# A transformer block with two attentions: the order of work between bursts of scores, held loads, and fewer products of zeros

## The chip, the cores and the metric

The kernel runs on the 8 cores of one Trainium2 chip. Each core takes 4 of the 32 batches, and the cores exchange nothing. The metric is device time in microseconds (us) of the slowest core. A core has a matrix engine (TensorE, PE; its weight loads are PEld), VectorE (DVE), ScalarE (ACT), GpSimd (POOL), and SyncE (SP), which here only issues DMAs. Each engine runs its own list of instructions in order and waits on semaphores that the others raise.

## The reference

For each batch of 128 tokens and 128 features, in float32 (16 heads of 8 features):

```
x = rmsnorm(tokens, attn_norm_w)
scale, shift = split(modulation @ film_w.T + film_b)
x = x * (1 + 0.1 * tanh(scale)) + shift
q, k, v = split(x @ qkv_w.T + qkv_b);  q, k = rope(q), rope(k)
tokens = tokens + attention(q, k, v, mask) @ out_w.T + out_b
cq = rmsnorm(tokens, sq_norm_w) @ wq.T + bq         # second attention
ck, cv = from rmsnorm(seq_tokens, s_norm_w)
update = (attention(cq, ck, cv, mask) @ mha_out_w.T + mha_out_b) * valid
tokens = tokens + sigmoid([tokens, update] @ gate_w.T + gate_b) * update
h = rmsnorm(tokens, ffn_norm_w);  g, val = split(h @ gu_w.T + gu_b)
return tokens + silu(g) * val @ down_w.T + down_b
```

Attention divides the scores by sqrt(8), masks padded keys and takes a softmax. Weights, biases and norms are random numbers.

## The kernel before

**Units and bursts.** A core has 8 units of attention: units 0 to 3 are the first attention of its batches 0 to 3, units 4 to 7 the second. The scores of a unit are computed twice. Pass a gives scores by query, of which VectorE takes the maximum of each head (`maxima`, line 796, 4 heads in one instruction, so 4 of them per unit). GpSimd splits the maxima into two bf16 parts (`split_tops`, lines 556 and 558), TensorE turns them (`turn_tops`, line 324), ScalarE copies them (`keep_top`, line 662). Pass b gives the scores transposed, with the turned maxima subtracted, and ScalarE takes the exponents (`exps`, line 656, also 4 per unit). TensorE weighs the values with them (`weigh(n, 0)` and `weigh(n, 1)`, line 339, half the heads each), and VectorE divides by the sums and turns the result (`divide`, lines 804 to 814). TensorE's work on scores is cut into 17 bursts, k = 0 to 16. A burst computes half of pass a of one unit together with half of pass b of the unit before it (lines 294 to 315). Two banks of PSUM take pass a and two take pass b, so a burst waits for the maxima and exponents of the burst before it. From burst 7 on, pass a of odd bursts begins a unit of the second attention and needs the cross query of that batch, copied by head.

**Pauses.** Between two bursts, TensorE does everything else, in an order written out by hand (the loop over `BURSTS`, once per engine). The pause after an even burst k is that of n = (k - 4) / 2, the pause after an odd one that of n = (k - 3) / 2. Before the change the order was as follows.

- TensorE, even: the output product of unit n (`out_product`), the cross query of batch n - 1 (`dense("cq")`), later the hidden units and the gate of the last part. Odd: `weigh(n, 0)`, `turn_tops`, the mean of squares of t1 (`mean_square`, line 360, key "ss2"), a down product of the last part, the mean of squares of t2 ("ss3"), `weigh(n, 1)`, then the roots turned into columns (`turn_root`, line 366).
- ScalarE, even: the two exponents, `square_2` (the square of t1, line 671), then `cross_heads`, four copies of the cross query by head (line 648), and later tanh of hidden units and gate. Odd: `square_3`, two exponents, `keep_top`, the copies of the means (`mean_of`, line 667).
- VectorE, even: `keep_norm2` (the normed tokens for the cross query, line 826), `keep_norm3`, `divide`, two maxima, `keep_t1` (t1 is the token sum after the first attention, line 821). Odd: `keep_t2`, two maxima.
- GpSimd: for each unit, first the root of an earlier mean (`root_of`, line 510), then `split_tops`; the bias rows of the hidden units are split before unit 4 (`split_gu`).

**Banks.** Everything but scores and weighing goes through three banks of PSUM (`ps_g`). `take` picks the one that was used longest ago, and waits until the readers of what it held are done.

**Start.** SP issues the loads one after the other: two halves of the tokens with the film's weights (line 488) between them, the identity, the q and k weights, the tables of the rotation, the v weights (line 493), then the side tokens, the middle weights and x by feature (lines 494 to 496). TensorE multiplies zeros (`warm_up`, line 229; each product has 512 columns) around the film's product: 7 before it, 6 after it, 3 ahead of the values, and 8 ahead of burst 0. It turns the normed tokens of a pair of batches ("xm", line 244), ScalarE applies the film to them (line 626), TensorE projects q and k of batches 0 and 1 (`rotated`, line 253, 8 products of 4 pieces in all), turns the second pair, and computes the values (line 259).

Of the kernel before, what the change touches and what calls it, by code (L numbers as in the profile page):

```python
# [54 lines left out]
WARM_0, WARM_1, WARM_2, WARM_3 = 7, 6, 3, 8  # L55
# [12 lines left out]
def build(nc, x_tok, x_feat, side_tok, mask, tables, cols, w_early, w_mid, w_late, gu_rows, out):  # L68
    with ExitStack() as ctx:
# [138 lines left out]
        def _(pe):  # L208
# [191 lines left out]
            for p in range(PAIRS):  # L400
                pe.wait_ge(x_normed, p + 1)
                turn(("xm", p), x_n, p * PB, PB, PB)
                if p == 0:
                    rotated(0)
                    rotated(1)
            warm_up(WARM_2)
            pe.wait_ge(wv_s, 16)
            taken(pe, ("xm", 1))
            values("v", xm, we[:, W_V, :])
            warm_up(WARM_3)  # L410
            for k in range(BURSTS):
                burst(k)
                half, even = divmod(k, 2)[0], k % 2 == 0
                if not even:
                    n = (k - 3) // 2
                    if n >= 0:
                        weigh(n, 0)
                    turn_tops(half)
                    if 1 <= n <= NB:
                        pe.wait_ge(sq2_set, n)  # L420
                        mean_square(("ss2", n - 1), sq2[:, of(n - 1)])
# [5 lines left out]
                    if n >= 5:  # L427
                        pe.wait_ge(sq3_set, n - 4)
                        mean_square(("ss3", n - 5), sq3[:, of(n - 5)])
                    if n >= 0:  # L430
                        weigh(n, 1)
                    if 1 <= n <= NB:
                        turn_root(("r2", n - 1), 2, n - 1)
# [3 lines left out]
                n = (k - 4) // 2  # L437
                if k == 0:
# [7 lines left out]
                if 0 <= n < NB:  # L446
                    out_product(n)
                if 1 <= n <= NB:
                    taken(pe, ("r2", n - 1))
                    dense(("cq", n - 1), wm[:, W_CQ, :], norm2[:, of(n - 1)], HT)  # L450
# [12 lines left out]
                if n >= 4:  # L463
                    gate_product(n - 4)
            weigh(7, 0)
            weigh(7, 1)
            a_over[0] = True
            pe.wait_ge(sq3_set, 3)
            mean_square(("ss3", 2), sq3[:, of(2)])
# [16 lines left out]
        def _(sp):  # L486
# [6 lines left out]
            sp.dma_start(we[:, W_V:, :], w_early[:, W_V:, :]).then_inc(wv_s, 16)  # L493
            sp.dma_start(s_in[:, :, :], side_tok).then_inc(s_in_s, 16)
# [12 lines left out]
        def _(pool):  # L507
# [89 lines left out]
            for n in range(2, UNITS):  # L597
                if n == 4:
                    split_gu()
                if 3 <= n <= 6:  # L600
                    root_of(("ss2", n - 3), 2, n - 3)
                if n == UNITS - 1:
                    root_of(("ss3", 0), 3, 0)
                split_tops(n)
                if n >= 6:
                    biased_t2(n - 6)
            root_of(("ss3", 1), 3, 1)
# [407 lines left out]
```

## Time and profile before

| | |
|---|---|
| runs | 122.79 us median of 3 (122.64 to 124.45) |
| the profiled execution | 122.87 us |
| its span on the slowest core (core 3) | 121.1 us |
| spans of the eight cores | 117.9 to 121.1 us |
| TensorE / weight loads | 90.8 us (75%) / 69.8 us (58%) |
| VectorE, ScalarE, GpSimd | 51.2 us (42%), 50.3 us (42%), 25.1 us (21%) |
| mean granted clock of TensorE, by core | 0.873 to 0.913 |

The span runs from the first to the last instruction of one core; the time of the execution also holds what lies around it. Busy shares are averages over the span. The granted clock is the share of TensorE's full clock that was granted: 1.00 is 2.4 GHz, 0.5 is 1.2 GHz, and a value between them for a stretch is a mix of both. A stretch of the start before the first record of the clock shows 1.00. All times below count from the first instruction of core 3.

### The profile page before, as it was taken

How to read it: one execution, taken by the hardware profiler on the slowest of the kernel's cores; microseconds unless marked ns; L12 is line 12 of the kernel's file. 1: busy time of each engine (PE TensorE's matmuls, PEld its weight loads, DVE VectorE, ACT ScalarE, POOL GpSimd, SP SyncE). 2: the span in 40 equal slices, each digit the busy share in tenths (PEclk: the TensorE clock that was granted, in tenths of full speed). 3: DMA queues.
4: the chain of work that ended last, by engine and by line, in shares of the span. 5: the costliest groups of instructions: out<-in, count | busy, mean ns of one | idle time of the engine just before them, and what ended most of it. 6: DMA issues, size and time to landing. Idle time of an engine off the chain costs nothing.

```text
span 121.1 us, 2738 instructions; the slowest of 8 cores (117.9 to 121.1 us)
## 1 busy us (share of the span) xinstructions
PE 90.8 (75%) x1122; PEld 69.8 (58%) x1122; DVE 51.2 (42%) x134; ACT 50.3 (42%) x130; POOL 25.1 (21%) x59
## 2 busy tenths in 40 slices
PE   5457999959989746992982899498698929844872
PEld 2033976749758535581751668476587827643661
DVE  0043270965655481272445427145543244432140
ACT  4236057073586355427427423762452543040010
POOL 6302033099301128101011010111111001211000
PEclk9999999995999998559589755959999985999689
DMA  2285000000270000000000000000000000000000
GB/s 72 41 284 192 0 0 0 5 3 0 33 299 13 5 0 0 5 0 0 5 0 0 0 8 0 0 0 5 0 0 22 5 0 0 27 0 0 22 0 22
DMA packets 2484, 3.24 MB, mean 27 GB/s; under 512 B 412, under 2 KB 1820, under 8 KB 2472
## 3 DMA queue, kind: packets, MB, share of 16 engines
q1 hardware_dynamic: 2184, 2.99, 7.8%
q8 instruction: 9, 0.15, 0.5%
q10 hardware_dynamic: 288, 0.08, 0.5%
q14 instruction: 3, 0.02, 0.1%
HBM read 2.80 MB, written 0.26 MB: 25 GB/s over the span
## 4 chain that ended last, share of the span: by engine, by line
PE 44%; issue 20%; DVE 14%; ACT 8%; POOL 6%; DMA 5%; POOLq 1%; SPq 0%; ACTq 0%; DVEq 0%
PE ps_a L309 6%; DVE top L796 6%; DMA we<-w_early 5%; PE ps_g L253 5%; PE ps_b L229 4%; PE ps_o L339 4%; PE ps_a L385 3%; POOL rt L510 3%; PE ps_a L294 3%; PE ps_g L385 2%; PE ps_g L264 2%; PE ps_g L366 2%; ACT probs L656 2%; PE ps_g L392 2%; PE ps_b L315 2%
## 5 line engine op out<-in xcount | busy, mean ns | idle before, releaser
L796 DVE TENSOR_REDUCE top<-ps_a 128x4 f32<-128x512 f32 x30 | 19.2, 679 | 19.0 <-PE ps_a L309 14.9
L656 ACT ACTIVATE probs<-ps_b 128x512 f32<-128x512 f32 x30 | 16.6, 594 | 24.2 <-PE ps_b L315 21.9
L309 PE MATMUL ps_a<-keys,by_head 32*128 32x128 f32 x240 | 18.8, 298 | 0.0
L315 PE MATMUL ps_b<-by_head,keys 32*128 32x128 f32 x240 | 18.3, 298 | 0.0
L309 PEld LDWEIGHTS ps_a<-keys,by_head 32*128 32x128 f32 x240 | 18.1, 209 | 0.3
L315 PEld LDWEIGHTS ps_b<-by_head,keys 32*128 32x128 f32 x240 | 17.9, 210 | 0.0
L339 PE MATMUL ps_o<-probs,v_pad 128*32 128x128 f32 x256 | 14.3, 365 | 0.2 <-ACT probs L656 0.2
L294 PE MATMUL ps_a<-ones_mask,pick 32*128 32x512 bf16 x30 | 7.0, 412 | 9.4 <-ACT by_head L648 4.8
L229 PE MATMUL ps_b<-warm 128*128 128x512 bf16 x24 | 9.1, 537 | 1.3 <-POOL warm L560 1.3
L339 PEld LDWEIGHTS ps_o<-probs,v_pad 128*32 128x32 f32 x256 | 8.4, 141 | 2.7 <-ACT probs L656 1.0
L510 POOL TENSOR_TENSOR rt<-ms,minus_half 128x1 f32<-128x1 f32 x8 | 4.5, 566 | 24.1 <-ACT ms L667 24.1
L294 PEld LDWEIGHTS ps_a<-ones_mask,pick 32*128 32x128 bf16 x30 | 1.7, 92 | 12.7 <-issue 7.9
L556 POOL CAST top_part<-top 128x16 bf16<-128x16 f32 x8 | 2.0, 254 | 29.0 <-DVE top L796 29.0
L253 PE MATMUL ps_g<-xm,we 128*128 128x128 f32 x32 | 7.0, 397 | 0.7 <-ACT xm L626 0.7
L253 PEld LDWEIGHTS ps_g<-xm,we 128*128 128x128 f32 x32 | 6.2, 295 | 1.4 <-issue 1.3
L304 PE MATMUL ps_b<-top_t,ones_mask 32*128 32x512 bf16 x30 | 6.3, 414 | 0.0
L648 ACT ACTIVATE by_head<-ps_g,cq_bias,col 128x128 f32<-128x128 f32 x16 | 6.0, 456 | 0.0
L392 PE MATMUL ps_g<-hid,wl 128*128 128x128 f32 x24 | 3.4, 283 | 3.5 <-DVE hid L849 3.5
L229 PEld LDWEIGHTS ps_b<-warm 128*128 128x128 bf16 x24 | 3.0, 134 | 4.9 <-issue 2.8
L536 POOL TENSOR_TENSOR t_bias<-t,col 128x128 f32<-128x128 f32 x4 | 1.6, 398 | 19.4 <-DVE t L834 19.4
L385 PEld LDWEIGHTS ps_g<-norm,wl 128*128 128x128 f32 x40 | 5.2, 192 | 0.7 <-DVE norm L839 0.6
L385 PE MATMUL ps_g<-norm,wl 128*128 128x128 f32 x40 | 5.4, 277 | 0.2 <-DVE norm L839 0.2
(142 smaller groups left out, 158.7 us busy)
## 6 DMA issues: line engine op xcount, KB each, us to landing
wl<-w_late SPq DMA_DIRECT2D x1, 960.0 KB, 7.2
x_in<-x_tok SPq DMA_DIRECT2D x2, 128.0 KB, 4.4
we<-w_early SPq DMA_DIRECT2D x1, 256.0 KB, 6.4
s_in<-side_tok SPq DMA_DIRECT2D x1, 256.0 KB, 6.3
wm<-w_mid SPq DMA_DIRECT2D x1, 256.0 KB, 6.4
x_t<-x_feat SPq DMA_DIRECT2D x1, 256.0 KB, 6.6
out<-result SPq DMA_DIRECT2D x4, 64.0 KB, 1.6
we<-w_early SPq DMA_DIRECT2D x1, 128.0 KB, 6.2
```

The source lines that it names most:

```text
L229: pe.matmul(ps_b[k % 2][:, :], warm[:, 0:128], warm[:, :], start=True, stop=True)
L253: mm = pe.matmul(to[:, of(i)], we[:, w, :], xm[:, of(b)], start=True, stop=True)
L294: pe.matmul(bank_of_a(n, j)[:, :].rearrange("q (h k) -> q h k", h=HT), pick[rows, :], ones_mask[rows, of(b)].unsqueeze(1).to_broadcast([QU ...
L304: pe.matmul(bank_of_b(n, j)[:, :], ones_mask[rows, of(b)], top_t[rows, n % 2, :], start=True, stop=False)
L309: mm = pe.matmul(bank_of_a(n, j)[:, of(h)], by_head[ph][rows, b, h, :], keys[ph][rows, of(b)], start=False, stop=h == HT - 1)
L315: mm = pe.matmul(bank_of_b(n, j)[:, of(h)], keys[ph][rows, of(b)], by_head[ph][rows, b, h, :], start=False, stop=h == HT - 1)
L339: mm = pe.matmul(ps_o[32 * c:32 * c + 32, u * 256:(u + 1) * 256].rearrange("p (b r q) -> p r b q", r=2, q=32)[:, r], v_pad[ph][:, b, at:at ...
L385: mm = pe.matmul(to[:, of(j)], wl[:, at + j, :], norm3[:, of(b)], start=False, stop=j == CH - 1)
L510: pool.tensor_tensor(rt[n][:, b:b + 1], ms[n][:, b:b + 1], minus_half[:, 0:1], ALU.pow).then_inc(root_set[n], 1)
L648: act.activation(by_head[CROSS][:, b, h, :], src[:, 0:S], ACT.Identity, bias=cq_bias[:, h:h + 1], scale=col[:, C_HEAD + h:C_HEAD + h + 1]) ...
L656: act.activation(probs[:, n % 2, j * HT * S:(j + 1) * HT * S], bank_of_b(n, j)[:, :], ACT.Exp, scale=SCALE).then_inc(exp_done, 1)
L796: dve.tensor_reduce(top[:, n, HT * j:HT * (j + 1)], bank_of_a(n, j)[:, :].rearrange("p (h k) -> p h k", h=HT), AX.X, ALU.max, negate=True) ...
```

## The change

Between bursts, the orders become these. TensorE, even: `out_product` first, later hidden units and gate, and as the last thing the mean of squares of t1 (ss2), with a wait for the square. Odd: first the turned root of norm 2, then the mean of squares of t2 (ss3) with its wait, `weigh(n, 0)`, `turn_tops`, the cross query (with a wait for norm2), `weigh(n, 1)`, the turned root of norm 3. After the last burst, ss3 moves between the two weighs of unit 7. ScalarE: `cross_heads` stands ahead of the exponents of the even pause, `square_2` ahead of the copy of the cross values, the copy of the ss2 mean at the head of the odd pause, and that of the ss3 mean between its two exponents. VectorE: t1 comes between the two maxima of the even pause, norm2 between those of the odd pause. GpSimd: `split_tops` comes ahead of the roots, the bias rows are split in the pass of unit 3, and root 3 of batch 0 one unit earlier.

At the start, the second pair of tokens is turned before the projections of q and k, the products of zeros become 9, 5, 0 and 3, and the wait for the copies of the second pair ahead of the values goes, as `take` now gives the values the bank that these copies read. SP waits for the q and k weights and for the tables before it issues the side tokens.

```diff
--- before.py
+++ after.py
@@ -52,7 +52,7 @@
 C_PICK = C_HEAD + HT
 C_REST, C_VB, C_CVB = C_PICK + 1, C_PICK + 2, C_PICK + 3
 N_C = C_CVB + 1
-WARM_0, WARM_1, WARM_2, WARM_3 = 7, 6, 3, 8
+WARM_0, WARM_1, WARM_2, WARM_3 = 9, 5, 0, 3
 I_EYE, I_COS, I_SIN = 0, 1, 2
 
 GU_G, GU_VAL, GU_ONES, N_GU = 0, D, 2 * D, 2 * D + CH * S
@@ -400,12 +400,9 @@
             for p in range(PAIRS):
                 pe.wait_ge(x_normed, p + 1)
                 turn(("xm", p), x_n, p * PB, PB, PB)
-                if p == 0:
-                    rotated(0)
-                    rotated(1)
-            warm_up(WARM_2)
+            rotated(0)
+            rotated(1)
             pe.wait_ge(wv_s, 16)
-            taken(pe, ("xm", 1))
             values("v", xm, we[:, W_V, :])
             warm_up(WARM_3)
             for k in range(BURSTS):
@@ -413,28 +410,30 @@
                 half, even = divmod(k, 2)[0], k % 2 == 0
                 if not even:
                     n = (k - 3) // 2
+                    if 1 <= n <= NB:
+                        turn_root(("r2", n - 1), 2, n - 1)
+                    if n >= 5:
+                        pe.wait_ge(sq3_set, n - 4)
+                        mean_square(("ss3", n - 5), sq3[:, of(n - 5)])
                     if n >= 0:
                         weigh(n, 0)
                     turn_tops(half)
-                    if 1 <= n <= NB:
-                        pe.wait_ge(sq2_set, n)
-                        mean_square(("ss2", n - 1), sq2[:, of(n - 1)])
                     if n == 0:
                         taken(pe, "side")
                         dense("ck", wm[:, W_CK, :], side_t[:, :])
                     if n >= 6:
                         down(n - 6)
-                    if n >= 5:
-                        pe.wait_ge(sq3_set, n - 4)
-                        mean_square(("ss3", n - 5), sq3[:, of(n - 5)])
+                    if 1 <= n <= NB:
+                        taken(pe, ("r2", n - 1))
+                        dense(("cq", n - 1), wm[:, W_CQ, :], norm2[:, of(n - 1)], HT)
                     if n >= 0:
                         weigh(n, 1)
-                    if 1 <= n <= NB:
-                        turn_root(("r2", n - 1), 2, n - 1)
                     if n >= 5:
                         turn_root(("r3", n - 5), 3, n - 5)
                     continue
                 n = (k - 4) // 2
+                if 0 <= n < NB:
+                    out_product(n)
                 if k == 0:
                     rotated(2)
                 if k == 2:
@@ -443,11 +442,6 @@
                     bias_product("ob", wm[:, W_OUT, :], C_VB)
                     pe.wait_ge(s_normed, 1)
                     turn("side", s_n, 0, NB, 1)
-                if 0 <= n < NB:
-                    out_product(n)
-                if 1 <= n <= NB:
-                    taken(pe, ("r2", n - 1))
-                    dense(("cq", n - 1), wm[:, W_CQ, :], norm2[:, of(n - 1)], HT)
                 if k == 4:
                     values("cv", side_t, wm[:, W_CV, :])
                 if k == 6:
@@ -462,11 +456,14 @@
                     hidden_units(n - 5, 1)
                 if n >= 4:
                     gate_product(n - 4)
+                if 0 <= n < NB:
+                    pe.wait_ge(sq2_set, n + 1)
+                    mean_square(("ss2", n), sq2[:, of(n)])
             weigh(7, 0)
+            pe.wait_ge(sq3_set, 3)
+            mean_square(("ss3", 2), sq3[:, of(2)])
             weigh(7, 1)
             a_over[0] = True
-            pe.wait_ge(sq3_set, 3)
-            mean_square(("ss3", 2), sq3[:, of(2)])
             down(1)
             turn_root(("r3", 2), 3, 2)
             hidden_units(2, 0)
@@ -491,6 +488,8 @@
             sp.dma_start(we[:, W_Q:W_V, :], w_early[:, W_Q:W_V, :]).then_inc(we_s, 16)
             sp.dma_start(turns[:, :, :], tables[:, I_COS:I_SIN + 1, :]).then_inc(turns_s, 16)
             sp.dma_start(we[:, W_V:, :], w_early[:, W_V:, :]).then_inc(wv_s, 16)
+            sp.wait_ge(we_s, 16)
+            sp.wait_ge(turns_s, 16)
             sp.dma_start(s_in[:, :, :], side_tok).then_inc(s_in_s, 16)
             sp.dma_start(wm[:, :, :], w_mid).then_inc(wm_s, 16)
             sp.dma_start(x_t[:, :], x_feat).then_inc(x_t_s, 16)
@@ -595,18 +594,16 @@
             split_tops(1)
             add_turned(3)
             for n in range(2, UNITS):
-                if n == 4:
+                split_tops(n)
+                if 2 <= n <= 5:
+                    root_of(("ss2", n - 2), 2, n - 2)
+                if n == 3:
                     split_gu()
-                if 3 <= n <= 6:
-                    root_of(("ss2", n - 3), 2, n - 3)
-                if n == UNITS - 1:
-                    root_of(("ss3", 0), 3, 0)
-                split_tops(n)
                 if n >= 6:
+                    root_of(("ss3", n - 6), 3, n - 6)
                     biased_t2(n - 6)
-            root_of(("ss3", 1), 3, 1)
+            root_of(("ss3", 2), 3, 2)
             biased_t2(2)
-            root_of(("ss3", 2), 3, 2)
             biased_t2(3)
             root_of(("ss3", 3), 3, 3)
 
@@ -722,12 +719,18 @@
             for k in range(BURSTS):
                 half, even = divmod(k, 2)[0], k % 2 == 0
                 n = (k - 4) // 2 if even else (k - 3) // 2
+                if not even and 1 <= n <= NB:
+                    mean_of(("ss2", n - 1), 2, n - 1)
                 if not even and n >= 5:
                     square_3(n - 5)
+                if even and 1 <= n <= NB:
+                    cross_heads(n - 1)
                 for step in b_steps(k)[:1]:
                     exps(*step)
                 if even and n >= 4:
                     update(n - 4)
+                if not even and n >= 5:
+                    mean_of(("ss3", n - 5), 3, n - 5)
                 for step in b_steps(k)[1:]:
                     exps(*step)
                 if not even:
@@ -739,21 +742,15 @@
                         src = full_in(act, "ck")
                         act.activation(keys[CROSS][:, :], src[:, :], ACT.Identity, bias=col[:, C_CKB:C_CKB + 1]
                                        ).then_inc(taken_sem("ck"), 1)
-                    if 1 <= n <= NB:
-                        mean_of(("ss2", n - 1), 2, n - 1)
-                    if n >= 5:
-                        mean_of(("ss3", n - 5), 3, n - 5)
                     continue
                 if k == 2:
                     src = full_in(act, "side")
                     act.activation(side_t[:, :], src[:, :], ACT.Copy, scale=col[:, C_SNW:C_SNW + 1]
                                    ).then_inc(taken_sem("side"), 1)
+                if 0 <= n < NB:
+                    square_2(n)
                 if k == 4:
                     keep_v("cv", CROSS)
-                if 0 <= n < NB:
-                    square_2(n)
-                if 1 <= n <= NB:
-                    cross_heads(n - 1)
                 if n >= 5:
                     hidden_tanh(n - 5)
                 if n >= 4:
@@ -891,16 +888,18 @@
             for k in range(BURSTS):
                 half, even = divmod(k, 2)[0], k % 2 == 0
                 n = (k - 4) // 2 if even else (k - 3) // 2
-                if even and 1 <= n <= NB:
-                    keep_norm2(n - 1)
                 if even and n >= 5:
                     keep_norm3(n - 5)
                 if not even and n >= 5:
                     keep_t2(n - 5)
                 if even and 0 <= n < UNITS - 1:
                     divide(n)
-                for step in a_steps(k):
+                for i, step in enumerate(a_steps(k)):
                     maxima(*step)
+                    if i == 0 and even and 0 <= n < NB:
+                        keep_t1(n)
+                    if i == 0 and not even and 1 <= n <= NB:
+                        keep_norm2(n - 1)
                 if k == 0:
                     rope(2)
                     dve.wait_ge(squared[1], NB)
@@ -911,8 +910,6 @@
                     src = full_in(dve, "ob")
                     dve.tensor_scalar(out_bias[:, :], src[:, 0:1], col[:, C_OB:C_OB + 1], None, ALU.add
                                       ).then_inc(taken_sem("ob"), 1)
-                if even and 0 <= n < NB:
-                    keep_t1(n)
                 if k == 6:
                     src = full_in(dve, "mob")
                     dve.tensor_scalar(mo_bias[:, :], src[:, 0:1], col[:, C_MOB:C_MOB + 1], None, ALU.add
```

## Rows read from the trace of the kernel before

**Rows 1.** Windows: length, PE PEld DVE ACT POOL busy, granted clock, DMA share, GB/s.
```profile
34.43:41.54 7.11, 5.80 (x126) 4.72 (x123) 4.02 (x9) 4.70 (x11) 1.09 (x3) 1.00 0.25 99
...
62.05:67.09 5.04, 1.97 (x42) 1.63 (x42) 2.99 (x8) 2.79 (x7) 0.53 (x2) 1.00 0.00 0
...
67.09:71.86 4.77, 4.55 (x75) 3.32 (x77) 1.29 (x2) 1.84 (x4) 0.55 (x1) 0.63 0.02 5
...
77.76:82.76 5.00, 4.65 (x75) 3.54 (x75) 1.87 (x4) 2.31 (x6) 0.94 (x2) 0.66 0.00 0
...
92.98:121.07 28.09, 18.50 (x165) 15.64 (x164) 9.57 (x24) 6.42 (x15) 2.01 (x4) 0.88 0.03 9
```

**Rows 2.** Timeline, even pause at 34.43: start, us, engine, line, operation, tiles, count.
```profile
35.66 0.31 DVE L814 STREAM_TRANSPOSE att<-quotient 128x128 f32<-128x128 f32 x1
...
35.90 0.65 DVE L796 TENSOR_REDUCE top<-ps_a 128x4 f32<-128x512 f32 x1
...
36.12 0.35 PE L351 MATMUL ps_g<-att,wm 128*128 128x128 f32 x1 [0.40 <-DVE att L814]
```

**Rows 3.** Timeline, even pause of a middle unit; in brackets idle before, and releaser.
```profile
64.27 0.39 PE L264 MATMUL ps_g<-norm,wm 128*128 128x128 f32 x2
...
64.92 0.33 DVE L821 SCALAR_TENSOR_TENSOR t<-ps_g,out_bias,x_t 128x128 f32<-128x128 f32 x1
...
65.28 0.31 ACT L671 ACTIVATE sq<-t 128x128 f32<-128x128 f32 x1 [0.75 <-DVE t L821]
...
65.50 1.49 ACT L648 ACTIVATE by_head<-ps_g,cq_bias,col 128x128 f32<-128x128 f32 x4
...
67.09 0.39 PE L294 MATMUL ps_a<-ones_mask,pick 32*128 32x512 bf16 x2 [2.43 <-ACT by_head L648]
```

**Rows 4.** Timeline, odd burst at 37.41 and the pause after it.
```profile
37.41 0.39 PE L294 MATMUL ps_a<-ones_mask,pick 32*128 32x512 bf16 x2
...
38.62 0.64 PE L339 MATMUL ps_o<-probs,v_pad 128*32 128x128 f32 x16
...
39.20 0.40 PE L324 MATMUL ps_g<-eye_b,top_part 128*128 128x128 bf16 x4
...
39.43 0.33 PE L360 MATMUL ps_g<-mean_col,sq 128*128 128x1 f32 x2
...
40.60 0.56 POOL L510 TENSOR_TENSOR rt<-ms,minus_half 128x1 f32<-128x1 f32 x1 [2.78 <-ACT ms L667]
...
41.31 0.29 PE L366 MATMUL ps_g<-eye,rt 128*128 128x128 f32 x1 [0.72 <-POOL rt L510]
```

**Rows 5.** Timeline after the last burst: both weighs of unit 7, the square.
```profile
100.14 1.94 PE L339 MATMUL ps_o<-probs,v_pad 128*32 128x128 f32 x32
...
101.31 0.31 ACT L687 ACTIVATE sq<-t 128x128 f32<-128x128 f32 x1 [0.69 <-DVE t L834]
```

**Rows 6.** Timeline of the start, up to the first burst.
```profile
8.29 2.72 PE L229 MATMUL ps_b<-warm 128*128 128x512 bf16 x6
...
9.40 0.87 DVE L887 TENSOR_TENSOR x_n<-x_in,rt 128x256 f32<-128x256 f32 x2
...
12.17 3.75 PE L253 MATMUL ps_g<-xm,we 128*128 128x128 f32 x16 [0.73 <-ACT xm L626]
...
15.41 0.29 DVE L787 TENSOR_TENSOR full_q<-full_q,sined_q 128x128 f32<-128x128 f32 x1
...
17.29 1.13 PE L259 MATMUL ps_g<-we,xm 128*128 128x128 f32 x8
...
17.38 0.69 ACT L640 ACTIVATE by_head<-full_q,col 128x128 f32<-128x128 f32 x2
...
18.26 1.89 PE L229 MATMUL ps_b<-warm 128*128 128x512 bf16 x8
```

**Rows 7.** Film weights (line 488), issue to landing: core 3, core 1.
```profile
DMA to landing us min/median/max: 6.2/6.2/6.2
...
DMA to landing us min/median/max: 3.6/3.6/3.6
```

## The prediction

> **What bounds the kernel now.** I began with the time of each core: the eight stand between 117.9 and 121.1 us, so one core's trace tells of all; I read the slowest. The page's busy shares (TensorE 75%, VectorE and ScalarE 42%) say that no engine is full, and its chain of waits passes through all of them in hundreds of short links, so it points at no single one. I therefore cut the span at the starts of the bursts and looked at each stretch [rows 1]. Two kinds alternate. A stretch that begins with an even burst takes 5.04 us and TensorE works for 1.97 of them, at a granted clock of 1.00; one that begins with an odd burst takes 4.77 and TensorE works for 4.55, but at 0.63, so at the lower of its two levels for most of it. The timeline of an even stretch shows why it is empty [rows 3]: the square of t1 ends at 65.59, the four copies of the cross query by head run from 65.50 to 66.99, and the next burst, which needs them, starts at 67.09 after 2.43 us of idle TensorE, and its releaser is that copy. These copies stand last in ScalarE's order though their source, the product at 64.27, is long done. So the middle of the kernel waits on an order of work, and the clock falls after each such wait.
>
> **The change, part by part.** The middle first. The product of the cross query moves from the even pause into the odd one before it, the copies go to the head of ScalarE's even pause, where they run beside the even burst, and the mean of squares of t1 moves the other way, into the even pause.
>
> *Even half, new, at full clock.* Let an even burst start at 0. From the unit at 34.43 [rows 1, 2], where nothing stood ahead of the division: the attention is out at 1.54, out_product runs from 1.69 to about 2.15 (a piece of 0.35 and a second overlapping it). VectorE takes the first maximum from 1.47 to 2.12 (0.65) and then t1 (0.33), which must wait for out_product: 2.22 to 2.55. The second maximum, until now ahead of t1, ends at about 3.15 and frees the second bank of the next burst. ScalarE squares t1 to 2.89 (0.31, a hand-over of 0.03 as between 65.25 and 65.28 [rows 3]), TensorE takes 0.15 to start, as after the attention [rows 2], and 0.33 for the mean [rows 4]: 3.37. The next burst can begin about then: **3.3 us**. The four copies (1.49 [rows 3]) begin with the end of the odd pause and are done before the first exponent at 1.4, so they are hidden by the burst; without that cover the 1.5 us come back.
>
> *Odd half, new.* An odd burst starts at 0; the next instruction follows at 1.21 (37.41 to 38.62 [rows 4]). The root is ready: the copy of the mean ends at about 0.45, GpSimd is through with splitting the maxima at about 0.5 and takes 0.56, so 1.15. Then come the turned root (0.23 to the next start), weigh (0.58), the turned maxima (0.23) [rows 4]. The cross query must wait for norm2 behind the first maximum, 1.3 + 0.65 + about 0.35 (the cost of t1, a product of the same kind) + 0.15 = 2.45, a fifth of a microsecond later than TensorE arrives; it takes 0.30 and the second weigh 0.57 until the next burst may start: **3.3 us**. The exponents (done at 2.5) and the copy of the turned maxima (3.1) are just in time. So a unit of 9.8 us [rows 1] becomes 6.6. From the start at 41.54 to that at 77.76 there are 36.2 us; now six halves of 3.3, and for the last, where products of the second attention and of the gate stand in place of out_product, 1.54 + 0.15 + 0.4 + 0.1 + 0.45 (the copy of the update, like one of the four of [rows 3]) + 0.6 of a last exponent = 3.2: 23.0. **Saved 13.2.**
>
> *The two units ahead of it.* From 34.43 to 41.54 there are 7.11 us. The wait for the square adds 0.35 in the first half (2.98 to about 3.35); the second shrinks to 3.3, as its root no longer stands between weigh and burst. **Saved 0.5.**
>
> *The unit from 77.76.* 5.00 us [rows 1]; the mean of t2's squares goes ahead of both weighs, so its root runs beside them. TensorE waits 0.2 for the square, then 1.21 + 0.2 + 0.3 + 0.58 + 0.23 + 0.58 + 0.23 = 3.3, and ScalarE's copy of the mean, now between the two exponents, adds 0.25: 3.55. **Saved 1.45.**
>
> *The two later places* where this mean stands ahead of a weigh gain nothing: TensorE was already busy there with hidden units, and now waits for a square with work behind it. At the end the square is out at 101.62, where the first of two weighs that take 1.94 from 100.14 ends at 101.1 [rows 5], so the second, and with it the division of the last unit, comes later by the half microsecond and the mean. Between nothing and 0.9 (both); I take **0.7 more** for both.
>
> *The start* [rows 6]. One product of zeros fewer after the film brings the first turned tokens forward by 0.43 (2.72 for six; x_n is ready at 9.83, so not more). The second pair is turned before the projections, while ScalarE copies the first pair, so its copies too are done before the projections end. These take 3.75 for 16 pieces as before, to 15.5 (12.17 - 0.43 + 3.75), and the values follow at once instead of at 17.29. Eight of their products take 1.13 at the rate of [rows 6] and 1.9 at the projections' (3.75/16 each); three products of zeros 0.7 (1.89 for eight) to 1.3 (2.72 for six). Burst 0 would start at 17.3 to 18.7; before, the eight of zeros end at 20.15, and it starts with that. Its inputs are earlier: the sum at 15.70 - 0.43, plus two copies (0.69) = 15.95. I take 17.9, the middle: **2.2 saved**. The nine products of zeros ahead of the film end at about 5.4 (2.72/6 each, from 1.3) and cost nothing on this core, whose film weights land 6.2 us after their issue [rows 7], at about 7.4.
>
> *The later loads.* SP now holds side tokens, middle weights and x by feature until the q and k weights and the tables have landed. The last of these is SP's sixth issue, near 3 us, and with the 6.2 of [rows 7] lands near 9.3. The film's weights stand ahead of them in the same queue: the wait is on other weights than the title says. From 10.0 at the latest the side tokens need 3.6 to 6.2 us (the ends of [rows 7]); ScalarE wants them at about 16, the middle weights and x_feat much later. Cost between 0 and 0.5; I take 0, since ScalarE has that slack ahead of burst 1. Nothing else waits on SP before line 498, which waited for GpSimd anyway.
>
> **Sum.** 121.07 - 2.2 - 0.5 - 13.2 - 1.45 + 0.7 = 104.4 of span; the profiled execution took 122.87, 1.8 more than its span (the median of the runs is 122.79, practically the same). **106.2 us.**
>
> **Rivals.** *1, the clock goes on falling.* The new even half still has a pause of about 0.9 us ahead of the mean. If the clock falls after it as it now does after 2.43 us, the odd half takes not 3.3 but up to 4.77 [rows 1], four times to 77.76 and once more after: 2 to 4 falls make 109 to 112. For it: it fell in every such unit. Against it: from 34.43 to 41.54 TensorE worked 5.80 of 7.11 us with short pauses and kept 1.00 [rows 1], and the new unit has some 5.3 of 6.6. The Trainium skill ("TensorE: Matmul & The Clock Gate", section "A second HAM failure mode: psum-queue depth-cycling") says that short pauses between groups of products, taken in each round through the PSUM banks, make the clock swing; by that this rival, and not the sum, would come about. The stretch from 34.43, which goes through banks too, does not bear it out.
>
> *2, the start gives nothing*, as the late loads or burst 0's inputs take up what the reordering frees: 106.2 + 2.2 = 108.4. Against it stand the free inputs at 15.95.
>
> *3, the wait does what its title says*, and film and tokens land sooner. Core 1 had the film's weights after 3.6 us and core 3 after 6.2 [rows 7], so up to 2.6 less: 103.6. Against it: the held loads are behind these in the queue.
>
> *4, slower.* With seven products of zeros fewer, and three in place of eight just ahead of burst 0, the clock is not granted at that burst and stays at 1.2 GHz. Then a pair of halves, 4.95 us of TensorE's work at full clock, takes some 10, so the middle gains nothing; the 10.2 us from the burst at 82.76 to that at 92.98, and the last stretch, now at 0.88 with 18.5 us of work [rows 1], lose some 6 and 8: 122.87 - 1 + 14 = 136. It decides only if the clock stays down past the unit that was at 82.76; a fall for one burst doesn't. Against it: the projections, values and burst 0 run without a pause, more tightly than before.
>
> **Numbers.** The sum 0.67 (alone 104 to 108.5), rival 1 0.17, rival 2 0.07, rival 3 0.05, rival 4 0.03, and 0.01 that it all cancels. The range 102.5 to 111.5 takes in rivals 2 and 3, all but the worst of rival 1, and the open ends of start and tail (0.7 and 0.9). What can be told from no change is about 2%, so beyond 120.3 or 125.2: faster 0.95, same 0.02, slower 0.03.
>
> **What would show it.** Right: even and odd bursts start about 3.3 us apart in the middle, no burst there released by a copy by head, the clock at 1.00 through it, burst 0 at about 17.9 on this core. Wrong: halves of 4 us and more, whose releaser names the step (a square: even half; norm2 or the root: odd half; none but a clock at 0.6: rival 1); a first exponent behind the copies by head; burst 1 released by side tokens; a last stretch that lost over a microsecond.

## The result, and the profile after

The changed kernel takes **107.56 us** (median of 4 runs, 107.28 to 107.88), and the kernel before, run beside it on the same chip, 122.9 (122.64 to 124.45): a ratio of 0.8725, with a 95% interval of 0.863 to 0.882. Forecast were 106.2, between 102.5 and 111.5. Some executions show a slower state, with a lower clock on one die: the ratio above is of the others alone, and the medians below, taken over all executions of a run, lie within 0.6 us of theirs, except in experiment 10 (108.0 against 106.0). Experiments 2 to 4 are compared with the changed kernel run again beside them (experiment 1). Beside the other two groups, 5 to 8 and 9 to 12, which ran on other chips, it was not run again; the kernel before took 123.3 and 124.1 beside them, so a difference of some 1 us between groups says nothing.

The page of the profiled execution (107.35 us), on core 1, the slowest: span, busy time of each engine and granted clock in 40 slices of 2.64 us (9 is full).

```profile
span 105.6 us, 2723 instructions; the slowest of 8 cores (100.9 to 105.6 us)
...
PE 83.1 (79%) x1115; PEld 64.9 (61%) x1115; DVE 51.3 (49%) x134; ACT 51.0 (48%) x130; POOL 24.9 (24%) x59
...
PEclk9995569965599999999999999999999855899599
```

VectorE and ScalarE work about as long as before; only TensorE has less busy time, as it runs less of it at the lower clock and has seven products of zeros fewer. The row of the clock has 20 slices of 9 in the middle and falls in three places: ahead of burst 0, around 25 us, and near the end. To find them I cut the span of core 1 at the same bursts as before (columns as in [rows 1]):

```profile
22.62:28.45 5.83, 5.83 (x52) 4.97 (x53) 2.70 (x8) 2.18 (x6) 4.82 (x9) 0.50 0.03 3
32.24:38.84 6.60, 6.11 (x127) 5.02 (x124) 4.38 (x10) 5.08 (x12) 1.09 (x3) 1.00 0.14 54
...
51.96:55.21 3.25, 2.06 (x45) 1.68 (x42) 2.83 (x7) 2.56 (x7) 0.05 (x1) 1.00 0.00 0
55.21:58.52 3.31, 3.31 (x76) 2.48 (x77) 1.55 (x3) 2.17 (x5) 0.95 (x3) 1.00 0.01 2
...
61.58:65.14 3.56, 3.39 (x76) 2.55 (x75) 1.87 (x4) 2.51 (x7) 1.19 (x3) 1.00 0.00 0
65.14:75.34 10.20, 8.75 (x126) 7.37 (x127) 5.00 (x12) 4.53 (x10) 1.44 (x4) 1.00 0.01 2
75.34:105.60 30.26, 20.13 (x165) 16.97 (x164) 9.49 (x24) 6.42 (x15) 1.86 (x4) 0.83 0.04 10
```

Set against the slowest core of before, term by term (us):

| stretch | before, core 3 | after, core 1 | difference | forecast |
|---|---|---|---|---|
| up to burst 0 | 20.08 | 16.78 | -3.3 | -2.2 |
| burst 0 to 4 | 14.35 | 15.46 | +1.1 | 0 |
| burst 4 to 6 | 7.11 | 6.60 | -0.5 | -0.5 |
| burst 6 to 13 | 36.22 | 22.74 | -13.5 | -13.2 |
| burst 13 to 14 | 5.00 | 3.56 | -1.4 | -1.45 |
| burst 14 to 16 | 10.22 | 10.20 | 0 | +0.7, with the next |
| burst 16 to the end | 28.09 | 30.26 | +2.2 | |
| span | 121.1 | 105.6 | -15.5 | -16.7 |

From burst 6 to 13 the eight cores agree to some hundredths. They differ in burst 0 (13.3 to 17.1, before 17.7 to 20.1), in the stretch from burst 2 to 3 (4.1 to 5.8, before 4.7 to 4.9) and in the last one (30.2 to 31.2, before 26.9 to 28.1). So the table's first two rows lean on which cores are slowest; in its last row every core of the changed kernel lies over every core of the kernel before, by 2.1 to 4.3.

**The middle.** Timeline of one unit on core 1 (columns as in [rows 2, 3]):

```profile
51.62 1.50 ACT L645 ACTIVATE by_head<-ps_g,cq_bias,col 128x128 f32<-128x128 f32 x4
...
51.96 0.39 PE L294 MATMUL ps_a<-ones_mask,pick 32*128 32x512 bf16 x2
...
53.65 0.46 PE L351 MATMUL ps_g<-att,wm 128*128 128x128 f32 x2 [0.40 <-DVE att L811]
54.15 0.35 DVE L818 SCALAR_TENSOR_TENSOR t<-ps_g,out_bias,x_t 128x128 f32<-128x128 f32 x1
54.41 0.68 DVE L793 TENSOR_REDUCE top<-ps_a 128x4 f32<-128x512 f32 x1
54.53 0.31 ACT L668 ACTIVATE sq<-t 128x128 f32<-128x128 f32 x1
54.89 0.38 PE L360 MATMUL ps_g<-mean_col,sq 128*128 128x1 f32 x2 [0.79 <-ACT sq L668]
...
55.21 0.39 PE L294 MATMUL ps_a<-ones_mask,pick 32*128 32x512 bf16 x2
...
56.42 0.32 PE L366 MATMUL ps_g<-eye,rt 128*128 128x128 f32 x1
```

The four copies by head that released the even burst in [rows 3] now run beside it, from 51.62. Output product, t1, square and mean follow one another, and the idle time ahead of the mean is 0.79. The turned root stands at the head of the odd pause, 1.21 after the burst's start, and TensorE does not wait for it.

**The start.** TensorE's rows of core 1, up to the last zeros ahead of burst 0 at 16.78:

```profile
10.13 1.08 PE L244 MATMUL ps_g<-eye,x_n 128*128 128x128 f32 x4 [1.25 <-DVE x_n L884]
...
11.51 3.75 PE L253 MATMUL ps_g<-xm,we 128*128 128x128 f32 x16 [0.30 <-ACT xm L623]
...
15.06 1.14 PE L259 MATMUL ps_g<-we,xm 128*128 128x128 f32 x8
...
16.03 0.81 PE L229 MATMUL ps_b<-warm 128*128 128x512 bf16 x3
```

Against [rows 6] the projections begin 0.66 earlier (forecast: 0.43) and take the same 3.75. From start to start it is 3.55 from the projections to the values, 0.97 from there to the zeros and 0.75 to burst 0.

**The end**, core 1, after the last burst. Compare [rows 5], where both weighs stand together and the square comes behind the first of them:

```profile
81.35 0.49 PE L370 MATMUL ps_g<-t,wl 128*128 128x128 f32 x2 [2.19 <-DVE hid L842]
...
82.00 0.64 PE L339 MATMUL ps_o<-probs,v_pad 128*32 128x128 f32 x16
...
83.52 0.58 PE L360 MATMUL ps_g<-mean_col,sq 128*128 128x1 f32 x2 [0.88 <-ACT sq L684]
84.03 1.08 PE L339 MATMUL ps_o<-probs,v_pad 128*32 128x128 f32 x16
...
85.04 2.08 PE L392 MATMUL ps_a<-hid,wl 128*128 128x128 f32 x8
...
85.18 0.45 DVE L801 STREAM_TRANSPOSE turned<-ps_o 128x256 f32<-128x256 f32 x1 [2.06 <-PE ps_o L339]
...
87.77 2.07 PE L385 MATMUL ps_g<-norm,wl 128*128 128x128 f32 x8
```

The same product, line 339, takes 0.64 ahead of the wait for the square and 1.08 behind it: the lower clock. The place of this fall differs by core. On six of the eight the first weigh already runs at the lower clock (42 to 44 ns from one of its products to the next, against 25), so there it fell about the end of the 2.19 us pause ahead of line 370, before the new wait. The kernel before has this pause too, and two of its cores fell there. On all cores but one the down product behind both weighs (line 392) is then still slow, some 236 ns from piece to piece. On all eight cores of the kernel before it takes 123 ns per piece, here on core 3:

```profile
102.44 1.14 PE L392 MATMUL ps_a<-hid,wl 128*128 128x128 f32 x8
```

On core 0 of the changed kernel the clock does not fall until the next long pause (2.60 ahead of the third down product), and its last stretch is 30.3 all the same.

**The held loads.** The issue of the side tokens on the page, KB and us to landing:

```profile
s_in<-side_tok SPq DMA_DIRECT2D x1, 256.0 KB, 2.7
```

The side tokens are issued at 9.41, when the tables have landed, and land by 12.14; ScalarE first reads them at 15.74. On the mean of the cores the tables land at 8.69 (before 9.46), the second tokens at 7.42 (7.90), the film's weights at 6.29 (5.95).

### The profile page after: what moved, and what is told of

Same layout as the page of the kernel before. It is cut to its first block, busy times and chain, and to the rows that moved or that the text cites. A ratio compares the mean times of both kernels' runs of the same rounds, so it can differ in the third digit from the quotient of the medians.

```text
span 105.6 us, 2723 instructions; the slowest of 8 cores (100.9 to 105.6 us)
## 1 busy us (share of the span) xinstructions
PE 83.1 (79%) x1115; PEld 64.9 (61%) x1115; DVE 51.3 (49%) x134; ACT 51.0 (48%) x130; POOL 24.9 (24%) x59
## 4 chain that ended last, share of the span: by engine, by line
PE 58%; DVE 16%; ACT 9%; DMA 6%; issue 6%; POOL 1%; SPq 1%; POOLq 1%; ACTq 0%; DVEq 0%
PE ps_o L339 9%; PE ps_a L309 7%; PE ps_g L385 6%; DMA x_in<-x_tok 6%; PE ps_g L253 5%; PE ps_g L264 3%; PE ps_a L294 3%; PE ps_a L392 3%; PE ps_g L360 3%; DVE top L793 2%; DVE turned L801 2%; PE ps_g L324 2%; ACT probs L653 2%; PE ps_g L351 2%; PE ps_g L366 2%
## 5 line engine op out<-in xcount | busy, mean ns | idle before, releaser
L309 PE MATMUL ps_a<-keys,by_head 32*128 32x128 f32 x240 | 17.3, 281 | 0.0
L315 PEld LDWEIGHTS ps_b<-by_head,keys 32*128 32x128 f32 x240 | 16.7, 196 | 0.0
L315 PE MATMUL ps_b<-by_head,keys 32*128 32x128 f32 x240 | 16.7, 280 | 0.0
L339 PE MATMUL ps_o<-probs,v_pad 128*32 128x128 f32 x256 | 10.7, 287 | 0.0
L385 PEld LDWEIGHTS ps_g<-norm,wl 128*128 128x128 f32 x56 | 9.0, 233 | 1.5 <-DVE norm L836 1.3
L385 PE MATMUL ps_g<-norm,wl 128*128 128x128 f32 x56 | 9.4, 322 | 0.2 <-DVE norm L836 0.2
L339 PEld LDWEIGHTS ps_o<-probs,v_pad 128*32 128x32 f32 x256 | 6.2, 112 | 2.3 <-ACT probs L653 0.8
L229 PE MATMUL ps_b<-warm 128*128 128x512 bf16 x17 | 6.1, 516 | 1.3 <-POOL warm L559 1.3
L392 PE MATMUL ps_a<-hid,wl 128*128 128x128 f32 x24 | 4.3, 336 | 3.5 <-DVE hid L846 3.5
L688 ACT ACTIVATE hid<-ps_g 128x512 f32<-128x512 f32 x4 | 2.4, 602 | 9.1 <-PE ps_g L385 9.1
L842 DVE SCALAR_TENSOR_TENSOR hid<-hid,ps_g 128x512 f32<-128x512 f32 x4 | 2.7, 687 | 7.5 <-ACT hid L688 7.5
L801 DVE STREAM_TRANSPOSE turned<-ps_o 128x256 f32<-128x256 f32 x8 | 3.6, 448 | 5.6 <-PE ps_o L339 5.6
L392 PEld LDWEIGHTS ps_a<-hid,wl 128*128 128x128 f32 x24 | 3.7, 237 | 4.2 <-issue 4.2
```

What stands on the lines that cost most here:

```text
L229: pe.matmul(ps_b[k % 2][:, :], warm[:, 0:128], warm[:, :], start=True, stop=True)
L309: mm = pe.matmul(bank_of_a(n, j)[:, of(h)], by_head[ph][rows, b, h, :], keys[ph][rows, of(b)], start=False, stop=h == HT - 1)
L315: mm = pe.matmul(bank_of_b(n, j)[:, of(h)], keys[ph][rows, of(b)], by_head[ph][rows, b, h, :], start=False, stop=h == HT - 1)
L339: mm = pe.matmul(ps_o[32 * c:32 * c + 32, u * 256:(u + 1) * 256].rearrange("p (b r q) -> p r b q", r=2, q=32)[:, r], v_pad[ph][:, b, at:at ...
L385: mm = pe.matmul(to[:, of(j)], wl[:, at + j, :], norm3[:, of(b)], start=False, stop=j == CH - 1)
L392: mm = pe.matmul(to[:, 0:S], wl[:, W_DOWN + j, :], hid[:, b, of(j)], start=j == 0, stop=j == CH - 1)
```

## The experiments

**1. The changed kernel again,** as the measure for the next three experiments.

> The changed kernel again, as the measure for the others of its group: 107.6 us, bursts 3.25 to 3.31 us apart in the middle, a last stretch (from the start of the last burst to the end of the span) of 30 to 31 us where the kernel before had 28.

Measured: 107.4, 107.51 and 107.79 us. A fourth execution, the profiled one, took 368.36, because of one core (below); its other cores show the same halves (3.25 and 3.31) and last stretches of 29.9 to 31.0.

**2. The old order at the end:** mean and wait behind both weighs of unit 7.

```diff
             weigh(7, 0)
+            weigh(7, 1)
+            a_over[0] = True
             pe.wait_ge(sq3_set, 3)
             mean_square(("ss3", 2), sq3[:, of(2)])
-            weigh(7, 1)
-            a_over[0] = True
```

> Only the end is put back: the mean of t2's squares of batch 2 comes behind both weighs of unit 7 again. Theory (the order costs it: TensorE stops for the square between the weighs, and the clock falls after that): the last stretch is 28.0 us again, the time 105.4. Rival (the last stretch grew because the clock falls at another place by chance, whatever the order): the last stretch stays at 30 to 31, the time within 0.5 of 107.6.

Measured: 105.14 (103.89 to 105.76), 2.4 less than the changed kernel; the last stretch is 26.9 to 28.9 on seven cores, 30.6 on one. The order at the end is what cost there. On five cores the weighs run at the lower clock here too, but the down product behind them takes 123 to 205 ns per piece (236 in experiment 1): the clock falls, and returns sooner.

**3. The changed order, with zeros in its wait:** `warm_up(4)` behind `weigh(7, 0)`.

> The changed kernel with four products of zeros (0.86 us at full clock) between the first weigh of unit 7 and the wait for the square, so that TensorE waits as long but is not idle. If the lower clock is what the new order costs: no fall there, the second weigh takes 0.65 us, the last stretch some 28.5 and the time 105.9. If the wait itself and what is queued behind it cost it: the last stretch stays at 30, the time at 107.6.

Measured: 106.67 (106.56 to 106.76), 0.8 less, so halfway between the two expectations; last stretches of 29.0 to 29.3 on half of the cores and 30.6 on the others. The second weigh takes 0.64 on seven cores, as expected, and the down product behind it runs at 126 ns on all. But on the four cores with 30.6 the clock had fallen ahead of the first weigh, and on all it falls again later (0.82 in the last stretch of core 6, 29.25 us). So a part of the price goes when the pause is filled.

**4. Nothing held:** the two waits of SP left out.

> The changed kernel without SP's two waits: side tokens, middle weights and x by feature are issued at 4 to 5.5 us as before. Theory (the hold changes nothing): first burst between 13 and 17 us as with the hold, time 107.6 within 0.4. Rival (the hold lets the early loads land sooner): second half of the tokens and tables land some 0.5 to 0.8 us later on the mean of the cores, the first bursts start later by as much, time 108.2.

Measured: 108.05 (107.56 to 108.53) against 107.4 to 107.79. Without the hold the tables land at 9.62 on the mean (8.7 to 9.1 in the kernels with it), yet burst 0 starts no later than in experiment 1 (16.4 in both). One core is later: core 5, the slowest, has its tables at 10.51 and burst 0 at 18.15. The hold is worth at most 0.5 us, then, and the ranges overlap.

**5 and 6. The start.** In 5 the old numbers of zeros with the new order of turns; in 6 also the old order, with its wait for the copies of the second pair.

```diff
-WARM_0, WARM_1, WARM_2, WARM_3 = 9, 5, 0, 3
+WARM_0, WARM_1, WARM_2, WARM_3 = 7, 6, 3, 8
...
             rotated(1)
+            warm_up(WARM_2)
             pe.wait_ge(wv_s, 16)
```

> The changed kernel with the earlier counts of products of zeros (7, 6, 3 and 8 in place of 9, 5, 0 and 3). Theory (they cost what they take, and buy nothing): the first burst starts some 2 to 2.5 us later on the mean of the cores (from 15.5 to about 17.8), the rest is unchanged, the time about 109.8. Rival (eight of them ahead of burst 0 keep the clock up later): the stretch from burst 2 to burst 3, 4.1 or 5.8 us with the change, is 4.1 on all cores, and the time is within 0.7 of 107.6.

> The changed kernel with the whole start of the kernel before: second pair of tokens turned after the projections, earlier counts of zeros. Theory (the order of the turns is worth about as much as the zeros): first burst at 18 to 20, some 1.2 us later than with the earlier counts alone, time about 111. Rival (the order is hidden, only the counts matter): as with the earlier counts alone, within 0.5.

Measured: 109.54 (109.17 to 110.36) and 111.19 (110.67 to 111.54). Burst 0 starts at 17.8 on the mean in both, against 16.4 in experiment 1 and 15.45 in the result. That the means agree does not show that the order of turns gives nothing: on four cores of experiment 6 the projections ran at the full clock throughout, on one of experiment 5. Projections and values on core 4 of experiment 5 and core 0 of experiment 6, both at the full clock:

```profile
10.56 2.02 PE L253 MATMUL ps_g<-xm,we 128*128 128x128 f32 x16 [0.34 <-ACT xm L624]
...
13.07 1.05 PE L259 MATMUL ps_g<-we,xm 128*128 128x128 f32 x8
```
```profile
11.43 2.02 PE L253 MATMUL ps_g<-xm,we 128*128 128x128 f32 x16 [0.73 <-ACT xm L626]
...
14.61 1.13 PE L259 MATMUL ps_g<-we,xm 128*128 128x128 f32 x8 [0.30 <-issue]
```

From the projections to the values it is 2.51 and 3.18, and to burst 0 5.22 and 5.97; in the changed kernel, where core 6 has the full clock, it is 1.86 and 3.55. So at the same clock the order of turns is worth some 0.7 and the zeros 1.7; where the projections ran at the lower clock, experiment 6 takes 7.8 to 7.9, experiment 5 6.9 to 7.8 and the changed kernel 5.3 to 5.9. The old order without the three zeros ahead of the values was not run.

The rest of the time lies where neither edit is. The stretch from burst 2 to 3, by the rival of experiment 5 4.1 on all cores, is that on one core only and 4.7 to 4.9 on the others. Windows from burst 2 to 3 and from 15 to 16 in experiment 5, on core 5:

```profile
23.92:28.83 4.91, 4.89 (x51) 4.21 (x53) 2.27 (x6) 2.20 (x6) 4.46 (x8) 0.65 0.00 2
71.03:77.08 6.05, 5.81 (x67) 4.71 (x68) 0.97 (x4) 2.51 (x6) 0.92 (x2) 0.72 0.01 3
```

The second takes 4.51 in the changed kernel; here, on six cores, the clock falls in it, and on five of experiment 6 it takes 6.82. What is changed at the start changes where the clock falls some 50 us later.

**7. The old loop and end, with the new start and the held loads.**

> The kernel before with the new start alone (order of the turns, counts of zeros, SP's waits); everything from burst 0 on is in the order of before, the end too. Theory (12 to 13 us come from the pauses between bursts, 2 from the start): from burst 6 to burst 13 36 us, last stretch 28, time about 120. Rival (an earlier start with fewer zeros keeps the clock up in the middle, so that much of the gain is the start's): from burst 6 to burst 13 under 32 us, time under 117.

Measured: 122.43 (121.67 to 123.46). Both expectations missed the time; from burst 6 to 13 it is 36.0 to 37.8, near the theory's 36 and far from the rival's 32. Burst 0 starts at 13.7 to 16.5, as early as it should, but the cores then part (span, mean clock):

```profile
core 1: 120.7 us, clock 0.800
core 2: 114.6 us, clock 0.911
```

Three cores end at 114 to 115 and keep the gain; five lose it to a lower clock in the loop or in the last stretch. The slowest counts, so with the old loop and end the new start is worth some 1 us (the kernel before beside it: 123.3), which is not clear of the scatter, where with the new one it is worth 3.6 (experiment 6 against the result); nearly the whole gain needs the loop.

**8. The kernel before, with zeros in the pauses that wait for the copies:** `warm_up(9)` behind the exponents of the even pauses after bursts 6 to 12. This keeps the wait and takes away the fall of the clock.

> The kernel before with nine products of zeros (1.9 us at full clock) in each even pause from burst 6 to 12, after the exponents there, where TensorE waits for the copies by head. It parts the wait from the clock. Theory (the even half is lost to the wait, the odd half to the clock that falls after it): the granted clock stays at 1.00 from burst 6 to 13, even halves stay at 5.0 us, odd halves go from 4.8-5.6 to about 4.1, time about 119. Rival (the clock is nothing, the order of the odd pause too holds it up): odd halves at 4.8 or more, time 122.8 or later.

Measured: 118.45 (117.91 to 121.16), a ratio of 0.959 (0.944 to 0.973). An even and an odd half, core 2:

```profile
59.72:64.76 5.04, 3.86 (x49) 2.42 (x50) 2.99 (x8) 2.79 (x7) 0.53 (x2) 1.00 0.00 0
64.76:68.87 4.11, 3.23 (x75) 2.47 (x77) 1.29 (x2) 1.73 (x4) 0.55 (x1) 1.00 0.01 4
```

The clock stays at 1.00 and the odd half falls from 4.77 [rows 1] to 4.11; the even half stays at 5.04 to the hundredth. From burst 6 to 13 it is 32.9, of which the zeros themselves cost 0.6 in the last half (5.40; core 0 of the kernel before takes 4.79 there without them, at a clock of 1.00). So of the 13.5 that the change saves there, some 3.9 are clock and 9.6 are the order of work with its waits.

**9 to 12. The end with the clock held.** 9: experiment 2 with zeros in two pauses. 10: experiment 2 with 6 zeros in the pause after burst 1. 11: both. 12: the changed kernel's own end, with the zeros of experiments 3 and 9.

```diff
+                if n >= 6:
+                    pe.wait_ge(exp_done, NQ * n + 6)
+                    warm_up(8)
                 if n >= 4:
                     gate_product(n - 4)
...
             gate_product(3)
+            warm_up(10)
```

> The changed kernel with the end in the old order (105.1 us by itself) and products of zeros in the two long waits of the end: eight after burst 16 ahead of the gate's product, ten ahead of the third down product. Theory (the clock's falls in the last stretch cost one to two microseconds): no fall between the last burst and the end, last stretch 25 to 26 us on every core (26.9 to 30.6 without them), time about 103.5. Rival (they come late for the clock or hold back real work): 105.1 or more.

> The changed kernel with the end in the old order and six products of zeros in the pause after burst 1 (three while GpSimd splits the first maxima, three while ScalarE copies them turned). Theory (the clock falls at burst 2 because TensorE waits there twice): from burst 2 to burst 3 4.1 us on all cores (5.8 on half of them now), first burst to burst 4 13.6 us, time about 103.3. Rival (the fall only comes later): another stretch grows by as much, time 105.1.

> Both together: old order at the end, products of zeros after burst 1, after burst 16 and ahead of the third down product. If both theories hold, their gains add: about 101.7 us, granted clock over 0.96 on all cores from burst 0 on. If a fall only moves, 103 or more.

> The changed kernel with its own order at the end and products of zeros in its three waits there (eight after burst 16, four ahead of the square, ten ahead of the third down product). Against the kernel with the old order at the end and the same zeros this is the order's price with the clock kept up. If the wait for the square is all that costs: it remains 2.3 us slower than that kernel, 105.8. If the clock costs the most of it: within 0.9, some 104.3.

Measured: 103.31 (102.69 to 103.7), 108.0 (105.61 to 110.2), 104.27 (103.2 to 104.79) and 104.09 (104.03 to 104.73). Experiment 9 is the best of all, 4.2 under the changed kernel; its last stretch is 25.9 on every core, in experiment 12 it is 26.6 on six and 27.8 to 27.9 on two. The end in 9, core 3:

```profile
79.52 1.90 PE L229 MATMUL ps_b<-warm 128*128 128x512 bf16 x8
...
82.41 1.08 PE L339 MATMUL ps_o<-probs,v_pad 128*32 128x128 f32 x32
...
83.93 0.38 PE L360 MATMUL ps_a<-mean_col,sq 128*128 128x1 f32 x2 [0.44 <-ACT sq L688]
...
86.12 1.16 PE L385 MATMUL ps_g<-norm,wl 128*128 128x128 f32 x8 [0.23 <-DVE norm L840]
```

and in 12, core 2:

```profile
81.13 0.65 PE L339 MATMUL ps_o<-probs,v_pad 128*32 128x128 f32 x16
...
82.65 0.38 PE L360 MATMUL ps_g<-mean_col,sq 128*128 128x1 f32 x2
...
82.96 0.64 PE L339 MATMUL ps_o<-probs,v_pad 128*32 128x128 f32 x16
...
85.57 1.16 PE L385 MATMUL ps_g<-norm,wl 128*128 128x128 f32 x8 [0.55 <-DVE norm L841]
```

From the first weigh to the hidden products it is 3.71 us in 9, 4.44 in 12 and 5.77 on core 1 of the changed kernel (82.00 to 87.77). At full clock the order itself costs 0.7, in this piece as in the whole stretch (25.9 to 26.6). Between the 26.6 of experiment 12 and the 30.2 to 31.2 of the changed kernel only the zeros differ, so that much is clock.

Zeros after burst 1 do what was expected of them on the spot and no more. Windows of experiment 10, core 0:

```profile
22.32:26.43 4.11, 3.46 (x52) 2.80 (x53) 2.80 (x8) 2.18 (x6) 3.83 (x6) 1.00 0.01 2
68.62:75.44 6.82, 6.64 (x66) 5.06 (x65) 0.98 (x4) 2.52 (x6) 0.92 (x2) 0.58 0.03 6
```

The stretch from burst 2 to 3 takes 4.1 on all eight cores, but on two the clock then falls from burst 15 on. In experiment 11 that stretch takes 6.0 on four cores. The fall had moved, and the time is no better than without these zeros.

## Why the prediction was right, and where it missed

**The middle was right**, by its steps and almost to the digit: even half 3.25 (forecast 3.3), odd half 3.31 (3.3), the last even half 3.05 (3.2), the unit from burst 13 3.56 (3.55), the two ahead 6.60 (6.6). In the even half the waits it named are the waits that remain, and the clock is 1.00 throughout. In the odd half two small misses cancel: the cross query starts 2.31 after the burst, not 2.45, with no wait for norm2, and the second weigh follows 0.42 later, not 0.30. Experiment 8 shows that the saving is mostly waits and only some 3.9 of 13.5 clock; the sum did not need that division, as it built the new halves from durations at full clock.

**The two later places: the term was mis-sized.** The forecast was 0.7, bounded by 0.9; burst 14 to 16 lost nothing, and the last stretch lost 2.2 on the slowest core, and over 3 on those that before had 26.9. The mechanism was the right one, the second weigh behind the wait for the square, and its direct price was right: 0.7 with the clock held (experiments 9 and 12). Left out was what TensorE's idle time costs after it. In the timeline of the changed kernel two pauses (2.19 ahead of line 370, 0.88 ahead of the mean) are followed by products at the lower clock up to 90 us; experiments 2 and 12 take away the order or the fall and win back 2.4 and 3.4. This is the last of the prediction's own signs of being wrong, a last stretch that lost over a microsecond. The kernel before had the first of these pauses too, and its last stretch a clock of 0.88 [rows 1]: the prediction took this clock as given.

**The start: a wrong choice between two ends, and a step left out.** Burst 0 is at 16.78 and not at 17.9. The values and the zeros ran at the cheap end that the text had set (17.3), the projections began a quarter of a microsecond sooner than it said, and the values followed them 0.2 sooner. (The middle of 17.3 and 18.7 is 18.0; the 17.9 taken for it changes nothing.) Both of its reasons hold, at the same clock: the fewer zeros with 1.7, the earlier turn of the second pair with some 0.7 (experiments 5 and 6). Not in the sum at all was the stretch from burst 2 to 3, 0.9 longer on this core, at a clock of 0.50, which, with 0.2 in the stretch behind it, takes back what the start had given beyond the forecast. That 2.2 are left of the start at burst 4, as forecast, is therefore luck: two misses of 1.1 cancel. Experiment 10 shows that the pause after burst 1 decides this fall: with zeros in it, no core has it.

**The loads.** The hold costs nothing, as forecast. The film's weights land no sooner, so rival 3 falls; the tables land 0.4 to 0.8 sooner in the runs with the hold, and the second tokens 0 to 0.5, which no run turned into a time that can be told apart.

**Rival 1** fell where it was put: with a pause of 0.8 in every unit the changed kernel's clock never fell between burst 4 and 16. The Trainium skill ("TensorE: Matmul & The Clock Gate", section "A second HAM failure mode: psum-queue depth-cycling") tells of a kernel whose clock swung with short pauses in each round through PSUM's banks; the 1.00 in all of these windows does not bear this out here. Falls after pauses there were, at two other places of which the rival did not speak. **Rival 2** fell: even on the slowest core, 2.2 of the start are left at burst 4. **Rival 4** did not come near: bursts 4 to 16 run at 1.00.

**What stays open:** why, with the same instructions, some cores take 4.1 and others 5.8 from burst 2 to 3, and why the falls of the clock move to burst 15 when something is changed at the start.

## What to carry to other kernels

Where two engines wait in turn, follow one unit hop by hop, move each copy beside work that doesn't need it, and add up the durations: here that gave six halves to within 0.05 us. Price a wait of TensorE twice, for itself and for the clock in the stretch behind it (here 0.7 and about 1.7), and look for such pauses in stretches that the change leaves alone as well. Zeros in a pause can hold the clock there, but look on every core at where the fall goes, as the slowest one sets the time.

## What the runs showed of the hardware

**The start differs by core through the clock.** The same 16 products of the projections take 3.75 on core 1 and, on core 6 of the same execution:

```profile
9.74 2.02 PE L253 MATMUL ps_g<-xm,we 128*128 128x128 f32 x16 [0.33 <-ACT xm L623]
```

Core 6 starts burst 0 at 13.29, and half of its lead of 3.5 comes from this alone.

**Loads issued by themselves land sooner.** The side tokens took 6.3 us on the mean with six other loads in flight, in the kernel before and in experiment 4 alike, and 2.8 when held.

**One execution went wrong on one core:** in experiment 1 core 4 took 366.6 us with the same program while the others took 103 to 106; every stretch took two and a half to five and a half times as long. It did not come again, and nothing here tells its cause.
